# Score products of a head stacked along 96 contraction rows, one matmul per query tile

## The edit

Each head's operands get a tile slot of 96 partitions: `q_stack` has q high, q high, q low, and `k_stack` has k high, k low, k high. One matmul over 96 rows then sums the three partial products. Each 32-row block of each stack is a transfer of 64 KB in SBUF. The GpSimd copy of k and the zeroing of `qz` go away; `k_parts` is one buffer where there were two.

```diff
-        k_low_sb = sb("k_low_sb", [P, DT, N], F32R)
-        qz = [sb(f"qz{i}", [P, HG, 2, DT, N], F32R) for i in range(2)]
+        q_stack = [sb(f"q_stack{i}", [P, HG, DT, N], F32R) for i in range(2)]
+        k_stack = [sb(f"k_stack{i}", [P, HG, DT, N], F32R) for i in range(2)]
...
+        k_parts = k_mixed[0]
...
-            for i in range(2):
-                nc.gpsimd.memset(qz[i][:].bitcast(F32).rearrange("p a b c d -> p (a b c d)"), 0.0).then_inc(qz_zeroed, 1)
...
+                def stack(dst, a, slot, src, done):
+                    sp.dma_start(dst[slot * DH:(slot + 1) * DH, a].bitcast(F32).rearrange("p t n -> p (t n)"),
+                                 src[a * DH:(a + 1) * DH].bitcast(F32).rearrange("p t n -> p (t n)")
+                                 ).then_inc(done, 16)
+
+                def stack_q(g):
+
                     sp.wait_ge(S["q_low"], g.count(1, 1))
                     part(sp)
                     wait(sp, S["scores_ps"], g.count(H, -H))
                     for a in range(HG):
-                        rows_a = slice(a * DH, (a + 1) * DH)
-                        beside = slice((a ^ 1) * DH, ((a ^ 1) + 1) * DH)
-                        sp.dma_start(qz[g.par][rows_a, a].bitcast(F32).rearrange("p a t n -> p (a t n)"),
-                                     q_parts[rows_a].bitcast(F32).rearrange("p a t n -> p (a t n)")
-                                     ).then_inc(self.qz_ready[g.par], 16)
-                        sp.dma_start(qz[g.par][beside, a, HIGH].bitcast(F32).rearrange("p t n -> p (t n)"),
-                                     q_parts[rows_a, HIGH].bitcast(F32).rearrange("p t n -> p (t n)")
-                                     ).then_inc(self.qz_ready[g.par], 16)
-
-                def mix_k(g):
+                        stack(q_stack[g.par], a, 0, q_parts[:, HIGH], self.q_stacked[g.par])
+                        stack(q_stack[g.par], a, 1, q_parts[:, HIGH], self.q_stacked[g.par])
+                        stack(q_stack[g.par], a, 2, q_parts[:, LOW], self.q_stacked[g.par])
+
+                def stack_k(g):
 
                     sp.wait_ge(S["k_low"], g.count(1, 1))
-                    sp.wait_ge(S["k_copied"], g.count(1, 1))
                     for a in range(HG):
-                        rows_a = slice(a * DH, (a + 1) * DH)
-                        beside = slice((a ^ 1) * DH, ((a ^ 1) + 1) * DH)
-                        sp.dma_start(k_mixed[g.par][beside, a % 2].bitcast(F32).rearrange("p t n -> p (t n)"),
-                                     k_low_sb[rows_a].bitcast(F32).rearrange("p t n -> p (t n)")
-                                     ).then_inc(self.k_mixed_ready[g.par], 16)
+                        stack(k_stack[g.par], a, 0, k_parts[:, HIGH], self.k_stacked[g.par])
+                        stack(k_stack[g.par], a, 1, k_parts[:, LOW], self.k_stacked[g.par])
+                        stack(k_stack[g.par], a, 2, k_parts[:, HIGH], self.k_stacked[g.par])
...
                     if h == 0:
-                        pe.wait_ge(self.qz_ready[g.par], g.turns(32 * HG, 32 * HG))
-                        pe.wait_ge(self.k_mixed_ready[g.par], g.turns(16 * HG, 16 * HG))
+                        pe.wait_ge(self.q_stacked[g.par], g.turns(48 * HG, 48 * HG))
+                        pe.wait_ge(self.k_stacked[g.par], g.turns(48 * HG, 48 * HG))
                     wait(pe, S["max_ready"], g.count(H, h - 1))
                     for qt in range(NT):
-                        for i in range(2):
-                            last = nc.tensor.matmul(ps[:, BANK_S + h % 2, qt * N:(qt + 1) * N],
-                                                    qz[g.par][:, a, i, ot, qt * P:(qt + 1) * P],
-                                                    k_mixed[g.par][:, a % 2, ot, :], start=(i == 0), stop=(i == 1))
+                        last = nc.tensor.matmul(ps[:, BANK_S + h % 2, qt * N:(qt + 1) * N],
+                                                q_stack[g.par][0:3 * DH, a, ot, qt * P:(qt + 1) * P],
+                                                k_stack[g.par][0:3 * DH, a, ot, :], start=True, stop=True)
...
                 def k_high(g):
                     act.wait_ge(S["k_ps"], g.count(1, 1))
-                    biased(k_mixed[g.par][:, 0], BANK_PROJ + 1, bias_k[self.L], S["k_high"])
+                    p = g + -1
+                    wait(act, self.k_stacked[p.par], p.turns(48 * HG, 48 * HG))
+                    biased(k_parts[:, HIGH], BANK_PROJ + 1, bias_k[self.L], S["k_high"])
...
                 def k_low(g):
                     dve.wait_ge(S["k_high"], g.count(1, 1))
-                    p = g + -1
-                    wait(dve, self.k_mixed_ready[p.par], p.turns(16 * HG, 16 * HG))
-                    biased_low(k_low_sb, BANK_PROJ + 1, bias_k[self.L], k_mixed[g.par][:, 0], S["k_low"])
+                    biased_low(k_parts[:, LOW], BANK_PROJ + 1, bias_k[self.L], k_parts[:, HIGH], S["k_low"])
```

More of the change, by code:

```diff
@@ L211, in graph_layers_kernel @@
         bias_product = sem("bias_product")
-        qz_zeroed = sem("qz_zeroed")
         prepared = sem("prepared")
@@ L620, in __init__ @@
             def __init__(self, L):
-                super().__init__(L, ["q_ps", "k_ps", "v_ps", "q_high", "q_low", "k_high", "k_copied", "k_low", "v_ready",
+                super().__init__(L, ["q_ps", "k_ps", "v_ps", "q_high", "q_low", "k_high", "k_low", "v_ready",
                                      "scores_ps", "max_ready", "exp_ready",
@@ L627, in __init__ @@
                                      "o_ready", "o_high", "o_low"])
-                self.qz_ready = [sem(f"L{L}_qz_ready{p}") for p in range(2)]
-                self.k_mixed_ready = [sem(f"L{L}_k_mixed_ready{p}") for p in range(2)]
+                self.q_stacked = [sem(f"L{L}_q_stacked{p}") for p in range(2)]
+                self.k_stacked = [sem(f"L{L}_k_stacked{p}") for p in range(2)]
             def sync(self, sp):
                 S = self.s
-                def spread_q(g):
-                    if g.is_number(0):
-                        sp.wait_ge(qz_zeroed, 2)
+                def stack(dst, a, slot, src, done):
[3 more added lines that the diff above has]
+                def stack_q(g):
                     sp.wait_ge(S["q_low"], g.count(1, 1))
@@ L668, in step @@
                     if g.has(1):
-                        spread_q(g + 1)
-                        mix_k(g + 1)
+                        stack_q(g + 1)
+                        stack_k(g + 1)
                     if g.has(-2):
@@ L676, in gpsimd @@
                 S = self.s
[L678 to L684, removed]
                 def step(g):
@@ L688, in step @@
                         self.pool_residual(pool, g + 1, [bias_o[self.L][:]] * NT)
-                        k_copy(g + 1)
                     if g.has(-2):
@@ L828, in q_high @@
                     p = g + -1
-                    wait(act, self.qz_ready[p.par], p.turns(32 * HG, 32 * HG))
+                    wait(act, self.q_stacked[p.par], p.turns(48 * HG, 48 * HG))
                     biased(q_parts[:, HIGH], BANK_PROJ, bias_q[self.L], S["q_high"])
```

## The computation

```python
q = split_heads(h @ Wq.T + bq)
k = split_heads(h @ Wk.T + bk)
v = split_heads(h @ Wv.T + bv)
scores = jnp.einsum('bhqd,bhkd->bhqk', q, k) * scale
scores = jnp.where((adj == 0)[None, None, :, :], -jnp.inf, scores)
attn = jax.nn.softmax(scores, axis=-1)
out = jnp.einsum('bhqk,bhkd->bhqd', attn, v)
return out.transpose(0, 2, 1, 3).reshape(b, n, D_MODEL) @ Wo.T + bo
...
x = _layernorm(x + attention(x, adj, ...), axis=-1)
```

## Baseline

| quantity | value |
|---|---|
| device time, median of 3 (lowest to highest) | 1470.17 us (1467.96 to 1470.79) |
| span of the profiled execution | 1467.1 us |
| TensorE matmul busy (PE) | 1380.2 us, 94% |
| VectorE busy (DVE) | 1237.5 us, 84% |
| ScalarE busy (ACT) | 1098.5 us, 75% |
| GpSimd busy (POOL) | 332.4 us, 23% |
| mean traffic of the 16 DMA engines | 95 GB/s |
| share of the chain that ended last | PE 81%, DVE 8%, issue 5%, ACT 2% |
| of it the score matmuls (line 733) | 16% |

### One profiled run, no edit

How to read it: one execution, slowest core, us unless ns; L and a number is a source line. 1 busy time by engine, 2 the same in 40 slices (tenths; PEclk the granted TensorE clock), 3 DMA queues, 4 the chain that set the end, 5 groups by cost and what they waited for, 6 DMA issues and landing times.

```text
span 1467.1 us, 40955 instructions
## 1 busy us (share of the span) xinstructions
PE 1380.2 (94%) x11768; PEld 1246.7 (85%) x11768; DVE 1237.5 (84%) x4289; ACT 1098.5 (75%) x3315; POOL 332.4 (23%) x658
## 2 busy tenths in 40 slices
PE   5999979999999999999689998799999999999996
PEld 4888878989899898989588887689888898989985
DVE  6888758888988899888768887589888988898887
ACT  3444468888888888888567775688888888888885
POOL 5555511111211111111012223111112111121110
PEclk9999989999999999999989999899999999999999
DMA  4333343334333343333112222433334333433331
GB/s 140 108 113 111 101 99 87 102 88 100 98 88 100 92 101 93 93 93 93 51 73 100 101 100 79 106 90 95 95 96 99 90 100 88 101 97 87 99 89 49
DMA packets 87601, 138.87 MB, mean 95 GB/s; under 512 B 18289, under 2 KB 38385, under 8 KB 87537
## 3 DMA queue, kind: packets, MB, share of 16 engines
q1 hardware_dynamic: 87536, 138.09, 34.8%
HBM read 12.20 MB, written 8.39 MB: 14 GB/s over the span
## 4 chain that ended last, share of the span: by engine, by line
PE 81%; DVE 8%; issue 5%; ACT 2%; DMA 1%; SPq 1%; DVEq 1%; POOL 1%; POOLq 0%; ACTq 0%
PE ps L237 34%; PE ps L733 16%; PE ps L743 16%; PE ps L758 9%; PE ps L403 3%; PE ps L772 2%; DVE stats L434 1%; DVE probs L1137 1%; DVE probs_t L1192 1%; DVE probs_t L1146 1%; PE ps L1063 1%; ACT probs L846 1%; DMA x_res<-y_out 0%; DMA x_in<-x_res 0%; DVE mean_var L442 0%
## 5 line engine op out<-in xcount | busy, mean ns | idle before, releaser
L846 ACT ACTIVATE probs<-probs,neg_max 128x256 f32<-128x256 f32 x1024 | 510.3, 502 | 59.2 <-DVE neg_max L924 55.9
L924 DVE CUSTOM_DVE_ANT_0 probs<-ps,mask 128x256 f32<-128x256 f32 x1024 | 391.0, 419 | 73.2 <-PE ps L733 68.9
L733 PE MATMUL ps<-k_mixed,qz 128*128 128x256 f32 x2048 | 347.5, 292 | 19.2 <-DMA x_res<-y_out 17.8
L743 PE MATMUL ps<-ident,probs 128*128 128x128 f32 x2048 | 315.2, 276 | 2.4 <-ACT probs L846 2.2
L733 PEld LDWEIGHTS ps<-k_mixed,qz 128*128 128x128 f32 x2048 | 281.1, 192 | 20.6 <-DMA x_res<-y_out 18.2
L743 PEld LDWEIGHTS ps<-ident,probs 128*128 128x128 f32 x2048 | 231.1, 140 | 57.9 <-issue 51.0
L854 ACT ACTIVATE probs_t<-ps 128x512 f32<-128x512 f32 x256 | 152.0, 594 | 121.9 <-PE ps L743 121.9
L932 DVE COPY probs_t<-ps 128x512 f32<-128x512 f32 x256 | 176.3, 688 | 42.2 <-PE ps L743 39.3
L846 ACT ACTIVATION_READ_ACCUMULATOR probs<-probs,neg_max 128x1 f32 x1024 | 196.0, 191 | 0.0
L682 POOL CAST k_mixed<-k_mixed 128x512 fp32r<-128x512 f32 x64 | 39.1, 611 | 651.0 <-ACT k_mixed L822 651.0
L758 PE MATMUL ps<-probs_t,v_sb 128*32 128x256 f32 x2048 | 137.0, 384 | 16.2 <-issue 11.2
(11 more groups left out here) (185 smaller groups left out, 3486.2 us busy)
## 6 DMA issues: line engine op xcount, KB each, us to landing
qz<-q_parts SPq DMA_DIRECT2D x256, 128.0 KB, 2.4
x_res<-y_out SPq DMA_DIRECT2D x96, 256.0 KB, 2.3
x_in<-x_res SPq DMA_DIRECT2D x96, 256.0 KB, 2.3
qz<-q_parts SPq DMA_DIRECT2D x256, 64.0 KB, 2.0
k_mixed<-k_low_sb SPq DMA_DIRECT2D x256, 64.0 KB, 2.0
x_in<-in_x SPq DMA_DIRECT2D x32, 256.0 KB, 2.8
out_y<-y_out SPq DMA_DIRECT2D x32, 256.0 KB, 2.2
x_res<-in_L_gnn_W SPq DMA_DIRECT2D x3, 256.0 KB, 4.8
```

The costliest lines, as they stand in the source:

```text
L733: last = nc.tensor.matmul(ps[:, BANK_S + h % 2, qt * N:(qt + 1) * N], qz[g.par][:, a, i, ot, qt * P:(qt + 1) * P], k_mixed[g.par][:, a % 2 ...
L743: last = nc.tensor.transpose(ps[:, BANK_PT + h % 2, kt * N + qt * P:kt * N + (qt + 1) * P], probs[:, h % 4, qt, kt * P:(kt + 1) * P], iden ...
L846: last = nc.scalar.activation(probs[:, h % 4, qt, :], probs[:, h % 4, qt, :], ACT.Exp, bias=neg_max[:, g.par, j:j + 1], scale=-1.0, accum_ ...
L924: last = nc.vector.tensor_tensor_reduce(probs[:, h % 4, qt, :], ps[:, BANK_S + h % 2, qt * N:(qt + 1) * N], mask[:, qt, :], -SCALE, HIGHES ...
```

## Measured

Slower: a run takes 33.1% more time than it did.

| | kernel before | changed kernel |
|---|---|---|
| device time, median | 1470.48 us | 1956.38 us |
| lowest to highest | 1467.96 to 1472.15 us | 1953.73 to 1957.14 us |
| mean granted TensorE clock of the profiled execution | 0.980 | 0.866 |

The changed kernel is slower: the ratio of its time to that of the kernel before is 1.331, with a 95% interval of 1.329 to 1.333, or 486 us. The profiled execution took 1955.3 us.

What follows compares the result with a forecast made beforehand. TensorE bounded the attention layers before; after, SP's 24 issues would set the step. 1470 us plus 371 us gives about 1841 us, a fallen clock's 180 us about 2020 us; partly applied, 1970 us, range 1805 to 2045.

Steps and rivals of the forecast that it cites:

- The queue's term: 24 SP issues between a graph's projection and its scores make a step 22.3 us, 5.8 us more: about 1841 us.
- The clock's term: TensorE idles 5 to 7 us each step, its clock halves, 2.8 us before the first issue doubles: 180 us more.
- Whether it falls: Whether TensorE's clock drops to 0.50 in each step's wait; given a little over half, partly applied.
- the full term: The clock falling in every step, 64 x 2.8 = 180 us on top of the queue's price: about 2020 us.
- TensorE's saving of 1.9 us a step: Dropping 16 of 32 score matmuls sheds 1.9 us a graph, about 120 us alone, worth nothing behind the queue.
- The figure of 1350 us: Strongest way to no loss: issue spacing shrinks to about 0.3 us, transfers hide, 1470 - 120 us; faster 0.03.

## Looking back

### Why the prediction was right

The cause of the loss is the number of transfers issued on one queue. Building the stacks takes 24 transfers a graph in place of 12, all from the SP queue, which issues one every 0.63 us, and they lie in a loop: the next graph's q is projected at the start of a step, its transfers can go out only after that, and the next step starts only when they have landed. Before, the twelve were hidden behind the step's 16.5 us of TensorE work. With 24 the loop itself is longer than the work: 23.94 us a step in the trace of the changed kernel, beside 16.52 us before, and 64 x 7.42 = 475 of the 486 us by which 1956.4 us lies above 1470.5 us. Two runs show that it is the number. The old kernel with its twelve transfers merely cut in two, same bytes and same matmuls, took 1971.5 us. The changed kernel with the same bytes in 6 transfers a graph, with rows not rearranged by head, took 1417.0 us.

Point by point:

- The queue's term was right. A step of 22.3 us was predicted for it (first issue at 5.8 us, 23 spacings of 0.63 us, landing 2.0 us). With the clock held up by added matmuls, a step took 22.21 us. Two small errors cancelled: the halved scores ahead of the first issue brought it to 5.49 us, and 0.24 us between landing and first matmul was not counted. That the spacing doesn't depend on size was right: 32 KB, 64 KB and 128 KB transfers all went out 0.6 us apart.
- The clock's term (TensorE idles in each step, its clock falls, and the work ahead of the first issue takes twice as long) had the right mechanism and was mis-sized: 2.8 us a step, 180 us in all, where keeping the clock up gave back 1.7 us a step and 100 us. The sum took the first stretch of the old kernel, with two scores of 0.48 us in its 2.83 us, and doubled all of it. In the changed kernel a score is 0.24 us, the clock was back before the second one, and q's projection did not double: 2.33 us in the step read and 2.57 us in a step read with 18 transfers a graph, beside 1.43 us. From the first score to the end of the second it took 4.22 us, and 2.58 us with the clock held up. The wait ahead of it was 6.25 us in the step read (5 to 7 predicted).
- Whether it falls was left open, at a little over half, partly applied. In the changed kernel it had fallen at the start of every step of the trace, so the full term would have given 2020 us. The forecast of 1970 us is 1841 us and 129 us of the 180 us, or 0.72 of them, and no row gives that share: a little over half would be some 1940 us. That 1956 us lies so near to 1970 us is luck, an oversized price that was weighted down. Queue and measured clock give 1841 + 100 = 1941 us; the 15 us left were in no term. In the trace 14 us of the 488 us by which the span grew lie outside the 62 steps from one graph to the next, where a layer starts and ends, and several of the first steps of each layer took 24.4 to 26.1 us.
- TensorE's saving of 1.9 us a step, from half as many score matmuls, was said to be worth nothing behind the queue, and it was worth almost nothing: 24 issues with the old 32 matmuls took 1971.5 us, and with the new 16, 1956.4 us. The figure of 1350 us for the change with hidden transfers was too good. With 6 transfers a graph it took 1417 us, 51 us less than the kernel before in place of 120 us. In that run's step the chain passes through VectorE, busy for 15.06 of 16 us, for about 5 us; that this is what held the rest back is read from the chain and was not tested.

The Trainium skill, page "DMA: Bandwidth & Descriptors", section "Rules for kernel authors", says to join many small transfers into a large one, and that two transfers to disjoint partition halves should be one transfer over 128 partitions. The runs agree: 1956, 1718 and 1417 us with 24, 18 and 6 issues of the same bytes, in the last two with k's or all blocks not arranged by head. The page "TensorE: Matmul & The Clock Gate" of the Trainium skill, section "HAM oscillation — how this bites in real kernels", describes loops whose wait for a transfer puts each new iteration back to the slow clock. The trace agrees: 1.00 to 0.50 in the wait of the step read, and 100 us of it recovered by keeping TensorE busy.

### What to carry to other kernels

Count the transfers that a queue must issue inside a loop of dependences, multiply by the spacing in the trace (0.63 us here), and compare with the step before adding any. A transfer that moves few bytes held the queue as long as a larger one: 0.63 us from 32 to 128 KB. Whether a second queue issuing half of the transfers would have hidden them was not tried. When a change gives an engine idle time in each step, price the clock as well, from rows at half clock, and only over the stretch until it is back. What saved matmuls are worth once the transfers are hidden depends on the next engine in line: here 0.8 us of 1.9 us a step, with VectorE at 94%.

### What the runs showed of the hardware beyond what was expected

The clock fell after a shorter wait than I had thought enough. With 18 transfers issued a graph in place of 24, TensorE waited 2.9 us a step (20.5 us in seven steps), with the granted clock at 1.00 until the wait ended, and it fell to 0.50 only after the matmuls had started again: 0.80 in the window from 1422, 0.50 from 1423, back to 0.99 in the one from 1426. So the cost came after the wait and not in it, and cutting the wait from 6.25 us to 2.9 us did not bring the start of the step back: the first issue was 7.11 us in, beside 7.20 us with the long wait and 5.49 us with full clock. In the kernel before, a wait of the same 2.9 us in a layer change ended at 724.10 with the clock at 1.00, and TensorE's work after it ran at full clock; the clock fell only in the window from 728, after a second wait, of 2.0 us.

The length of the wait alone does not decide it, as other steps of the run with 18 issues show. After waits of 2.55 us (ended at 605.39) and 2.60 us (644.29) the clock fell to 0.50 within 2 us; after waits of 2.57, 2.63, 2.68 and 2.72 us (ended at 342.02, 383.17, 625.58 and 1175.06) it stayed at 1.00 through the start of the step. From one graph's first issue to the next these four took 18.8 to 19.0 us and most others 20.3 to 20.5 us, so the same kernel shows the price of the fallen clock a second time, about 1.5 us a step, and 18.8 us is near the 18.4 us that was expected without a fall. What decides between a fall and none was not tried.
